# Two groups of a recurrence half a step apart, tile operations at other places, 24 batches beside the last pair

**Trace summary.** How to read it: one execution, slowest core, us unless ns; L and a number is a source line. 1 busy time by engine, 2 the same in 40 slices (tenths; PEclk the granted TensorE clock), 3 DMA queues, 4 the chain that set the end, 5 groups by cost and what they waited for, 6 DMA issues and landing times. The chain is left out here.

```text
span 8079.8 us, 271556 instructions
## 1 busy us (share of the span) xinstructions
PE 6099.3 (75%) x110960; PEld 5314.3 (66%) x110960; DVE 4380.2 (54%) x8175; ACT 4626.6 (57%) x12582; POOL 4108.8 (51%) x1564
## 2 busy tenths in 40 slices
PE   8988777777677777687776787776566666699999
PEld 6777666666566666676666666665455555588888
DVE  2222466566566666566666666665566556622222
ACT  4444566555565555565555565555676766544444
POOL 0000187676487777387767387776366655400000
PEclk9999898788888888898888888887778777799999
DMA  2222322221322221322221322222201110000000
GB/s 47 41 48 47 104 47 62 61 59 37 97 47 62 63 57 35 104 49 59 59 63 29 105 47 62 55 63 56 95 18 35 40 38 14 12 19 16 19 16 13
DMA packets 778773, 404.05 MB, mean 50 GB/s; under 512 B 687242, under 2 KB 728468, under 8 KB 772116
## 3 DMA queue, kind: packets, MB, share of 16 engines
q1 hardware_dynamic: 777620, 387.35, 20.0%
HBM read 188.07 MB, written 178.19 MB: 45 GB/s over the span
## 5 line engine op out<-in xcount | busy, mean ns | idle before, releaser
L312 DVE TENSOR_REDUCE sums<-prod 128x64 f32<-128x4288 f32 (+31 forms) x640 | 1948.9, 3045 | 533.4 <-issue 280.7
L1557 PE MATMUL ffn_up<-ffn_x2T,ffn_w 128*128 128x256 f32 x3200 | 885.5, 417 | 374.7 <-ACT ffn_hid L1611 373.6
L285 POOL TENSOR_TENSOR prod<-KU,expo 128x3840 f32<-128x3840 f32 x160 | 1147.7, 7173 | 0.0
L285 POOL TENSOR_TENSOR prod<-SA,expo 128x3840 f32<-128x3840 f32 x160 | 1146.8, 7167 | 0.0
L759 PE MATMUL xps<-X,PQ 64*64 64x64 f32 x20480 | 942.6, 240 | 265.4 <-ACT PQ L1127 212.7
L759 PEld LDWEIGHTS xps<-X,PQ 64*64 64x64 f32 x20480 | 828.6, 153 | 364.0 <-issue 363.4
L1611 ACT ACTIVATE ffn_hid<-ffn_up,ffn_b 128x256 f32<-128x256 f32 x1600 | 692.8, 471 | 640.2 <-PE ffn_up L1557 632.0
L270 POOL TENSOR_TENSOR prod<-KU,expo 128x576 f32<-128x576 f32 (+11 forms) x240 | 708.8, 2966 | 529.8 <-ACT expo L374 528.8
L1568 PEld LDWEIGHTS ffn_dn<-ffn_w,ffn_hid 128*128 128x128 f32 x6400 | 905.6, 219 | 84.5 <-ACT ffn_hid L1611 42.9
L786 PE MATMUL ring<-PQ 64*64 64x64 f32 x20480 | 923.2, 232 | 45.3 <-ACT kqT L1112 20.6
L1568 PE MATMUL ffn_dn<-ffn_w,ffn_hid 128*128 128x128 f32 x6400 | 910.5, 303 | 46.2 <-ACT ffn_hid L1611 40.1
(11 more groups left out here) (126 smaller groups left out, 10739.3 us busy)
## 6 DMA issues: line engine op xcount, KB each, us to landing
s_scratch<-level SPq DMA_DIRECT2D x640, 128.0 KB, 2.8
SA<-s_scratch SPq DMA_DIRECT2D x20, 2048.0 KB, 14.2
KU<-s_scratch SPq DMA_DIRECT2D x20, 2048.0 KB, 9.8
rk_scratch<-soft SPq DMA_DIRECT2D x160, 128.0 KB, 2.7
rkrow<-soft SPq DMA_DIRECT2D x80, 256.0 KB, 2.4
u_scratch<-X SPq DMA_DIRECT2D x160, 128.0 KB, 2.7
z_scratch<-zrow SPq DMA_DIRECT2D x160, 128.0 KB, 2.7
h_scratch<-Z SPq DMA_DIRECT2D x80, 256.0 KB, 3.2
```

Source lines behind the costliest of these rows:

```text
L285: pool.tensor_tensor(self.value_columns(g, t, m, D), self.state_of(g, t)[:, m:D, :], self.expo[g][:, m:D].unsqueeze(2).to_broadcast([P, D ...
L312: dve.tensor_reduce(self.sums[g][:, t % 2, :], self.value_columns(g, t, 0, columns(t)).rearrange("p s d -> p d s"), AX_X, ALU.add).then_in ...
L1557: pe.matmul(up[slot][:, 0:T], w1[:, e, f * P:(f + 1) * P], x2T[par][:], start=True, stop=True)\
```

**Old kernel.**

| | before |
|---|---|
| time, median of 3 runs | 8094.71 us (8083.46 to 8098.73) |
| time of the profiled execution | 8081.61 us |
| its span | 8079.8 us |
| PE busy | 6099.3 us (75%) |
| ACT busy | 4626.6 us (57%) |
| DVE busy | 4380.2 us (54%) |
| POOL busy | 4108.8 us (51%) |
| mean granted clock of TensorE | 0.856 |

**Reference program.**

```python
def rec_step(carry, inp):          # 64 steps, for 158 frames x 8 heads
    R, h = carry
    zt, kt, vt, bt = inp
    qh = softmax(h)
    v_old = einsum('bhij,bhj->bhi', R, kt)
    R = R + (bt * (vt - v_old))[..., :, None] * kt[..., None, :]
    h = zt + einsum('bhij,bhj->bhi', R, qh)
    return (R, h), h
...
hr = gelu(einsum('td,efd->etf', t, rw1) + rb1)     # 8 routed experts, weights of the top 2
oe = einsum('etf,edf->etd', hr, rw2) + rb2         # (and 2 shared experts for every token)
```

**Patch.** The list of parts is reordered from step 32 on, so that group 1 stands half a step behind group 0. The places of the tile's operations between the parts are changed on DVE, ACT and POOL, and the last pair is spread over 24 batches of the feed-forward block in place of 16. No operation is added or removed.

```diff
-PARTS = [(kind, t, g) for t in range(S) for kind in (KEY, SCORE, VALUE, STATE) for g in range(2)]
+PARTS = [(kind, t, g) for t in range(STATE_FIRST) for kind in (KEY, SCORE, VALUE, STATE) for g in range(2)]
+for t in range(STATE_FIRST, S):
+    PARTS += [(KEY, t, 0)] + ([(STATE, t - 1, 1)] if t > STATE_FIRST else []) + [(SCORE, t, 0), (VALUE, t, 0),
+                                                                              (KEY, t, 1), (STATE, t, 0),
+                                                                              (SCORE, t, 1), (VALUE, t, 1)]
+PARTS += [(STATE, S - 1, 1)]
...
 BATCH = 2
-BESIDE = 16
+BESIDE = 24
...
                 if ln is not None:
                     norm1_stats(ln)
-                recur(x, k, 0.50, 0.58)
+                recur(x, k, 0.460, 0.520)
                 mask_causal_grams(i, 0)
-                recur(x, k, 0.58, 0.62)
+                recur(x, k, 0.520, 0.580)
+                mask_causal_grams(i, 1)
+                recur(x, k, 0.580, 0.600)
                 if ln is not None:
                     norm1(ln)
-                recur(x, k, 0.62, 0.68)
-                mask_causal_grams(i, 1)
-                recur(x, k, 0.68, 0.78)
+                recur(x, k, 0.600, 0.740)
                 if ln is not None:
                     norm2(ln)
-                recur(x, k, 0.78, 0.86)
+                recur(x, k, 0.740, 0.780)
                 if rest is not None:
                     mask_strict_grams(rest, 0)
-                recur(x, k, 0.86, 0.88)
+                recur(x, k, 0.780, 0.800)
                 if rest is not None:
                     mask_strict_grams(rest, 1)
-                recur(x, k, 0.88, 0.92)
+                recur(x, k, 0.800, 0.840)
                 if rest is not None:
                     mask_strict_grams(rest, 2)
-                recur(x, k, 0.92, 0.95)
+                recur(x, k, 0.840, 0.880)
                 if rest is not None:
                     mask_strict_grams(rest, 3)
-                recur(x, k, 0.95, 1.00)
+                recur(x, k, 0.880, 1.000)
...
+                recur(x, k, 0.000, 0.020)
                 copy_first(i, 0)
-                recur(x, k, 0.000, 0.023)
+                recur(x, k, 0.020, 0.035)
                 copy_first(i, 1)
-                recur(x, k, 0.023, 0.047)
+                recur(x, k, 0.035, 0.050)
                 copy_first(i, 2)
-                recur(x, k, 0.047, 0.070)
+                recur(x, k, 0.050, 0.065)
                 copy_first(i, 3)
-                recur(x, k, 0.070, 0.093)
+                recur(x, k, 0.065, 0.080)
                 if rest is not None:
                     exp_rates(rest)
-                recur(x, k, 0.093, 0.117)
+                recur(x, k, 0.080, 0.100)
                 if rest is not None:
                     exp_rows(rest, 0)
-                recur(x, k, 0.117, 0.140)
-                round_(i, 0, x, k, 0.140, 0.280)
+                recur(x, k, 0.100, 0.110)
+                round_(i, 0, x, k, 0.110, 0.230)
                 if rest is not None:
                     exp_rows(rest, 1)
-                recur(x, k, 0.280, 0.300)
+                recur(x, k, 0.230, 0.250)
+                round_(i, 1, x, k, 0.250, 0.360)
...
-                recur(x, k, 0.00, 0.49)
+                recur(x, k, 0.000, 0.380)
                 if rest is not None:
                     normalise(rest, 0)
-                recur(x, k, 0.49, 0.53)
+                recur(x, k, 0.380, 0.420)
                 if rest is not None:
                     normalise(rest, 1)
-                recur(x, k, 0.53, 0.56)
+                recur(x, k, 0.420, 0.480)
+                if rest is not None:
+                    normalise(rest, 2)
+                recur(x, k, 0.480, 0.540)
                 if ln is not None:
                     rstd_of(ln, 0)
-                recur(x, k, 0.56, 0.58)
-                if rest is not None:
-                    normalise(rest, 2)
-                recur(x, k, 0.58, 0.70)
+                recur(x, k, 0.540, 0.680)
                 if ln is not None:
                     rstd_of(ln, 1)
-                recur(x, k, 0.70, 1.00)
+                recur(x, k, 0.680, 1.000)
```

More of the change, by code:

```diff
@@ L1020, in body @@
             def body(i, rest, ln, x, k):
-                recur(x, k, 0.00, 0.12)
+                recur(x, k, 0.000, 0.100)
                 if rest is not None:
                     rates(rest)
-                recur(x, k, 0.12, 0.14)
+                recur(x, k, 0.100, 0.120)
                 if rest is not None:
                     shift(rest, 0)
-                recur(x, k, 0.14, 0.18)
+                recur(x, k, 0.120, 0.160)
                 if rest is not None:
                     shift(rest, 1)
-                recur(x, k, 0.18, 0.32)
+                recur(x, k, 0.160, 0.260)
@@ L1032, in body @@
+                if rest is not None:
+                    sums(rest, 0)
+                recur(x, k, 0.260, 0.300)
                 if rest is not None:
                     shift(rest, 2)
-                recur(x, k, 0.32, 0.34)
+                recur(x, k, 0.300, 0.320)
                 if rest is not None:
-                    sums(rest, 0)
-                recur(x, k, 0.34, 0.36)
+                    sums(rest, 1)
+                recur(x, k, 0.320, 0.340)
                 if rest is not None:
@@ L1039, in body @@
                     scale_values(rest, 0)
-                recur(x, k, 0.36, 0.38)
-                if rest is not None:
-                    sums(rest, 1)
-                recur(x, k, 0.38, 0.42)
+                recur(x, k, 0.340, 0.420)
                 if rest is not None:
                     sums(rest, 2)
-                recur(x, k, 0.42, 0.46)
+                recur(x, k, 0.420, 0.440)
                 if rest is not None:
                     scale_values(rest, 1)
-                recur(x, k, 0.46, 0.50)
+                recur(x, k, 0.440, 0.460)
@@ L1209, in body @@
+                round_(i, 1, x, k, 0.250, 0.360)
                 if rest is not None:
                     exp_rows(rest, 2)
-                recur(x, k, 0.300, 0.320)
-                round_(i, 1, x, k, 0.320, 0.460)
-                round_(i, 2, x, k, 0.460, 0.620)
+                recur(x, k, 0.360, 0.400)
+                round_(i, 2, x, k, 0.400, 0.520)
+                recur(x, k, 0.520, 0.550)
                 if rest is not None:
                     copy_turned(rest)
-                recur(x, k, 0.620, 0.646)
+                recur(x, k, 0.550, 0.570)
@@ L1217, in body @@
                 copy_last(i, 0)
-                recur(x, k, 0.646, 0.671)
+                recur(x, k, 0.570, 0.585)
                 copy_x(i, 3, 0)
-                recur(x, k, 0.671, 0.697)
+                recur(x, k, 0.585, 0.600)
                 copy_last(i, 1)
-                recur(x, k, 0.697, 0.723)
+                recur(x, k, 0.600, 0.615)
                 copy_last(i, 2)
-                recur(x, k, 0.723, 0.749)
+                recur(x, k, 0.615, 0.630)
                 copy_x(i, 3, 1)
-                recur(x, k, 0.749, 0.774)
+                recur(x, k, 0.630, 0.645)
@@ L1227, in body @@
                 copy_last(i, 3)
-                recur(x, k, 0.774, 0.800)
+                recur(x, k, 0.645, 0.670)
                 copy_x(i, 4, 0)
-                recur(x, k, 0.800, 0.825)
+                recur(x, k, 0.670, 0.690)
                 copy_x(i, 4, 1)
-                recur(x, k, 0.825, 0.850)
+                recur(x, k, 0.690, 0.730)
                 copy_temp(i, 0)
-                recur(x, k, 0.850, 0.875)
+                recur(x, k, 0.730, 0.750)
                 copy_temp(i, 1)
-                recur(x, k, 0.875, 0.890)
+                recur(x, k, 0.750, 0.790)
@@ L1237, in body @@
                 if ln is not None:
                     norm2(ln)
-                recur(x, k, 0.890, 0.900)
+                recur(x, k, 0.790, 0.800)
                 if ln is not None:
                     scale_normedT(ln)
-                recur(x, k, 0.900, 0.925)
+                recur(x, k, 0.800, 0.820)
                 copy_x(i, 5, 0)
-                recur(x, k, 0.925, 0.950)
+                recur(x, k, 0.820, 0.840)
                 copy_x(i, 5, 1)
-                recur(x, k, 0.950, 0.975)
@@ L1247, in body @@
[L1247 to L1251, removed]
+                recur(x, k, 0.840, 0.860)
+                copy_z(i)
+                recur(x, k, 0.860, 0.890)
+                copy_level(i, 0)
+                recur(x, k, 0.890, 0.920)
+                copy_level(i, 1)
+                recur(x, k, 0.920, 0.950)
+                copy_level(i, 2)
@@ L1253, in _ @@
+                recur(x, k, 0.950, 0.975)
+                copy_level(i, 3)
+                recur(x, k, 0.975, 1.000)
             schedule(act, prologue, body, lambda x: None)
```

**Outcome.** The kernel now needs 5.3% less time.

The change makes the kernel faster: 7665.07 us (median of 4 runs, 7662.55 to 7666.56) against 8090.57 us (median of 4 runs), a ratio of 0.9473 with a 95% interval of 0.9457 to 0.949.

A forecast was written before the change was run, and what follows sets the result against it. The prediction took a recurrence, not one full engine, to hold the kernel, with POOL's own work as the bound. From 8,095 us it took 256 (tiles) and 257 (batches), about 7,580, and predicted 7,600 us, 7,380 to 7,860.

The forecast's parts named there:

- 256 us from the tiles: Late steps beside the tiles: 2 us a step, 64 us a pair over 32 late steps, 256 us over four pairs.
- 257 from the batches: Last pair's feed-forward batches: 24 beside the recurrence and sixteen alone take 2,173 us against 2,430, 257 us less.
- What bounds the tiles: Late steps beside tiles: a recurrence holds the kernel, no engine is full; POOL idles 5.61 us of a 24.2 us step.
- POOL's own work: Stretches of sixteen tiles beside a pair: POOL's busy time, 815 us of 1,190, is the bound.
- about half of the idle back: Late steps beside tiles: half of POOL's idle time is regained, 2 us a step; early steps gain little.
- the 61 us: Batches beside the last pair: each meets a third fewer steps and takes 61 us, not 85; 24 take 1,464 us.
- The strongest way to the other side: Tiles and batches: two waits per step add 4 us per tile, 24 batches gain nothing; 8,350 us, slower 0.09.

**Why the prediction was right in its sum, by luck, and wrong in the size of both terms.**

The forecast was 7,600 us with a range of 7,380 to 7,860; measured were 7665.07 us. The main cause of the outcome is that the engines idle less beside the tiles: the tiles end 424 us earlier (5204.5 against 5628.7 us), with PE's idle time there 343 us shorter, and the rest of the kernel gained nothing. The forecast had 256 us from the tiles and 257 from the batches. The first is 168 us too little and the second 266 too much; they partly cancel, and that the sum lies 65 us below the measured time is luck.

**What bounds the tiles: right.** The prediction said that in a late step POOL multiplies for both groups, then stands idle while DVE reduces both. Half a step apart, DVE reduces one group while POOL works for the other. In 650 us of late steps of the first pair POOL idled 185 us before, 142 with the new order alone and 113 after the whole change. A late step there fell from 24.0 to 21.0 us; with the new order alone, at the old places, it was 22.3, with the new places alone 23.5. POOL's own work, which the prediction called the bound, wasn't reached: sixteen tiles beside a pair take about 1,079 us now, and POOL is busy some 820 of them.

**The size of that gain: too small.** The prediction took "about half of the idle back", put it at 2 us a step, 256 us over four pairs, and nothing for the places of the tile operations. The half was right and its size wrong. Half of the one idle time that the prediction read, 5.61 us, is 2.8 and not 2; over the late steps of the first pair POOL idled 6.8 us a step before and 3.7 after. The late steps of all four pairs gave 346 us. For the order alone, 2 us a step was near: 1.7 a step, 206 us in the late steps and 188 in all. The places were the missing term: alone they gave 135, mostly outside the late steps, and 100 more came only with both, which makes 424.

The places don't add up engine by engine. With the order half a step apart, DVE's places without the others' cost 251 us (the tiles end at 5,691 us instead of 5,440), DVE's and POOL's without ACT's cost 263, and all three gain 236. ACT's places alone and POOL's alone weren't measured, so it stays open whether ACT's would carry the gain without DVE's. Where the engines disagree is seen in one wait: between 890 and 2,000 us PE waited 19 us for one normalising activation of ACT with all places old, 49 with DVE's new ones alone, 50 with DVE's and POOL's, and 15 with all three. The 30 to 35 us more are about half of the 63 that each stretch of sixteen tiles lost; which single place matters stays open.

**24 batches beside the last pair: wrong.** The prediction took 61 us for each of them and a gain of 257 us. They took (2459.9 less 16 times 44.4) / 24, about 73 us each, and the part behind the tiles grew by 9 us. The step that failed is the 61 us, which the prediction gave no working for. It said that each batch meets a third fewer steps. A batch beside the recurrence cost 85 us by its count, 41 more than a batch alone; a third off the 41 gives 72 us a batch, close to what was measured, and no gain. By 61 the recurrence would add 400 us to its batches; it added 675 before the change and 684 after. The second thing left out is that the order has a price there. With the groups in step, 24 batches instead of 16 gave 84 us (2366.7 against 2451.1), a third of the forecast. Half a step apart costs 93 us with 24 batches (2459.9) and 47 with 16 (2498.4). With 30 batches, half a step apart, the part behind the tiles took 2419.3 us: spreading the recurrence thinner goes on helping, but by 5 to 7 us a batch.

**Why the order costs time beside the batches.** ACT alternates between Exp for the recurrence and Gelu for the batches, and where it changes from one to the other a table load of 1.28 us stands before the activation. The order hardly changes the number of loads: with 24 batches there are 263 beside the last pair in step and 265 half a step apart. It changes what they delay. Here is ACT before the change, in step:

```profile
6516.52 0.29 ACT L371 ACTIVATE shift<-minus_max,einv 128x1 f32<-128x1 f32 x1 [4.57 <-DVE minus_max L316]
6516.84 1.28 ACT L374 ACT_TABLE_LOAD   x1
6518.13 0.44 ACT L374 ACTIVATE expo<-sums,shift,einv 128x64 f32<-128x64 f32 x1
...
6518.92 1.28 ACT L1611 ACT_TABLE_LOAD   x1
6520.21 0.47 ACT L1611 ACTIVATE ffn_hid<-ffn_up,ffn_b 128x256 f32<-128x256 f32 x1
6521.57 0.29 ACT L371 ACTIVATE shift<-minus_max,einv 128x1 f32<-128x1 f32 x1 [0.89 <-DVE minus_max L316]
```

And DVE's reduction of the second group meanwhile:

```profile
6516.35 4.88 DVE L312 TENSOR_REDUCE sums<-prod 128x64 f32<-128x4544 f32 x1
```

ACT waits 4.57 us for the first group's reduction; the two loads after it fall into the 4.88 us in which DVE reduces the second group, for which ACT then waits only 0.89. After the change the reductions lie apart: the next one on DVE starts 9.1 us after the load, at 6321.81, and the loads no longer fall into its time:

```profile
6312.45 0.29 ACT L376 ACTIVATE shift<-minus_max,einv 128x1 f32<-128x1 f32 x1 [3.16 <-DVE minus_max L321]
6312.76 1.28 ACT L379 ACT_TABLE_LOAD   x1
...
6314.85 1.28 ACT L1622 ACT_TABLE_LOAD   x1
6316.14 1.20 ACT L1622 ACTIVATE ffn_hid<-ffn_up,ffn_b 128x256 f32<-128x256 f32 x3
...
6327.03 0.29 ACT L376 ACTIVATE shift<-minus_max,einv 128x1 f32<-128x1 f32 x1 [1.33 <-DVE minus_max L321]
...
6344.30 0.29 ACT L376 ACTIVATE shift<-minus_max,einv 128x1 f32<-128x1 f32 x1 [4.99 <-DVE minus_max L321]
```

Over the stretch beside the last pair, with 24 batches each, ACT waited 147.5 us for these reductions in step and 203.6 half a step apart, and PE waited 305.5 and 388.8 us for ACT's hidden layer. In step:

```profile
PE ffn_up L1563 <- ACT ffn_hid L1617: 305.5, 110, 39.7
...
ACT shift L371 <- DVE minus_max L316: 147.5, 68, 13.5
```

PE has little to spare in these batches (95 of 100 us busy when they are alone), so what it waits is hardly made up. The test is to leave Gelu out of the batches beside the last pair, which leaves no table to change there: then the order costs 29 us (2193.1 against 2164.0, one execution each), not 93. So the loads account for 64 us of the order's cost. Another kernel with Gelu, 24 batches and the last pair in step, but ACT's old places beside the tiles, took 2351.7 us there; by that one the order costs 108 us and the loads account for 79. The remaining 29 us aren't a longer wait: without loads ACT waited 244 us for the reductions in step and 233 half a step apart, and PE's busy time was 25 us longer half a step apart, at a clock of 0.86 against 0.88. What makes these 29 us isn't shown. In all, the loads were worth 267 us of the part behind the tiles. The Trainium skill ("ScalarE: Activation LUTs", section "Table sets: the hidden batching unit") gives the rule to batch activations by table set; exp and gelu stand in different sets there, and this trace agrees with its 110 loads for Exp and 133 for Gelu.

**The strongest way to the other side: half right, and in the wrong stretch.** The prediction feared that two separate waits a step would stall tile copies and activations twice, and that 24 batches would gain nothing. The tiles didn't suffer on balance, 188 us were gained with the order alone; the batches did, for the larger part through table loads, of which the tiles have none after the first (the trace of the kernel after has none from 890 to 5,150 us). That 24 batches gain nothing is what the whole change showed, 2459.9 us against 2451.1, though as a sum of two terms. A batch beside the last pair still takes about 62 us without the table loads, against 44 for a batch alone. Candidates for the rest are ACT's wait for DVE and a lower granted clock of TensorE, 0.88 there against 0.96 in the batches alone; their shares weren't separated.

**What to carry to other kernels.**

Two dependent chains on the same two engines gained from standing half a period apart in the stage where the third engine that joins them loads no tables, and lost in the stage where it does; check each stage by itself, since the same order gave 188 us in one stage and cost 93 in another. A mixed kernel can be better than either: the order half a step apart for the tiles and in step for the last pair left the part behind the tiles 108 us shorter, though no kernel had this together with all the new places. Places of operations between the parts of a chain have to be judged as a set: with the order half a step apart, moving those of DVE alone made the tiles 251 us longer, and moving those of all three engines made them 236 us shorter. When a cost is spread over more batches, work out the new cost of one batch from the old one: here that gives 72 us, where the forecast had 61.

**What the runs showed of the hardware.**

A change of ACT's table takes 1283 ns on average in both groups of loads beside the last pair, and the next activation begins right behind it: the shift of 0.29 us from 6516.52, the load at 6516.84, the exponentials at 6518.13. A kernel with 258 fewer of them took 267 us less behind the tiles. The Trainium skill ("ScalarE: Activation LUTs", section "What ACT_TABLE_LOAD costs") states the same 1283 ns, but adds 1380 ns of draining for each switch; here no such gap stands before or behind a load, and the measurement decides: 1.28 us on the engine.

The granted clock of TensorE, a mean over stretches at its two levels of 1.2 and 2.4 GHz, was higher where PE idled less. It was 0.78 in the sixteen batches beside the last pair before (849 of 1,303 us busy), 0.83 in the 24 after (1,185 of 1,661) and 0.96 in the batches alone (379 of 400):

```profile
5712.00:7015.00 1303.00, 848.66 (x4416) 722.27 (x4416) 811.83 (x1278) 905.57 (x2190) 760.22 (x239) 0.78 0.09 26
7200.00:7600.00 400.00, 379.14 (x2491) 341.45 (x2490) 107.85 (x468) 192.99 (x416) 6.20 (x9) 0.96 0.07 18
```

After the change:

```profile
5293.00:6954.00 1661.00, 1184.76 (x6624) 1038.65 (x6624) 836.86 (x1694) 1077.39 (x2561) 771.20 (x247) 0.83 0.08 25
```

PE's matmuls took 192 ns on average in the first stretch (848.66 us by 4,416), 179 in the last, and 152 in the batches alone. So a batch beside the last pair costs PE more busy time than a batch alone, beside what PE waits.
